# A list of token and weight pairs, 256 scatters each: 96 entries stay scatters, 160 become one-hot matrix products

### What does this kernel compute?

```python
top_p, top_i = jax.lax.top_k(probs, TOP_K)               # N = 16384 tokens, TOP_K = 2, 8 experts
top_p = top_p / jnp.sum(top_p, -1, keepdims=True)
flat_exp = top_i.reshape(-1)
order = jnp.argsort(flat_exp)                            # stable: by expert, then by token
...
within = jnp.arange(N * TOP_K) - offsets[sorted_exp]
keep = within < cap
slot = jnp.where(keep, sorted_exp * cap + within, N_EXP * cap)
tok_id = order // TOP_K
padded_tokens = zeros.at[slot].set(x[tok_id])
padded_probs  = zeros.at[slot].set(top_p.reshape(-1)[order])
padded_ids    = zeros.at[slot].set(tok_id)
exp_out = gelu(exp_in @ moe_w1) @ moe_w2                 # per expert
moe = zeros.at[padded_ids].add(exp_out * padded_probs)
```

### What was edited?

Of the 256 entries (pairs of choice and tile), numbers 0, 3 and 6 of every eight are still scattered by GpSimd: 96. The other 160 go another way. For each, VectorE makes three tiles: twice a 128 by 128 one-hot of the slot's lane, scaled by the token number and by the weight, and a 128 by 270 one-hot of the slot's column. TensorE multiplies them, two products for an entry, and adds all 160 entries up in one accumulation in two PSUM banks. Four sets of tiles go round in a ring. ScalarE then copies the sums into the SBUF tile `made`, which lives on into the next stage. The list in DRAM now begins as zeros, and token numbers are kept as number minus 16384, so that 0 means an empty place. The expert stage adds the list that it read to `made`, puts 16384 back, and names the dump row in empty places, in six VectorE instructions with a wait between most of them where there was one cast.

```diff
+    ENTRIES = [(k, tile) for tile in range(TILES) for k in range(TOPK)]
+    BY_POOL, BY_MATMUL = ENTRIES[0::8] + ENTRIES[3::8] + ENTRIES[6::8], [
+        e for j in (1, 2, 4, 5, 7) for e in ENTRIES[j::8]]
+    HOT_RING = 4
...
+        hot_lane = sb("hot_lane", [P, HOT_RING, 2, P])
+        hot_column = sb("hot_column", [P, HOT_RING, COLS])
+        list_bank = al.ps("list_bank", [P, 2, 512])
...
-            sp.wait_ge(step, STEP_EMPTY)
+            sp.wait_ge(const, 1)
             sp.dma_start(info.rearrange("(p c) z -> p (c z)", p=P), empty[:].rearrange("p c z -> p (c z)")).then_inc(emptied, 16)
...
-            for n in range(TILES * TOPK):
-                tile, k = n // TOPK, n % TOPK
+            for n, (k, tile) in enumerate(BY_POOL):
                 turn = n // SCATTERS_OPEN
                 if n % SCATTERS_OPEN == 0:
                     wait(pool, scattered[turn % 2], 16 * SCATTERS_OPEN * (turn // 2))
                 nc.gpsimd.indirect_dma_start(info, ..., entry[:, k, tile], None, ...)
...
         def _(act):
+            act.wait_ge(all_placed, 1)
+            nc.scalar.copy(made[:].rearrange("p c z -> p z c"), list_bank[:, :, 0:COLS])
...
         def _(pe):
+            for n in range(len(BY_MATMUL)):
+                pe.wait_ge(hot, n + 1)
+                for z in range(2):
+                    ins = nc.tensor.matmul(list_bank[:, z, 0:COLS], hot_lane[:, n % HOT_RING, z], hot_column[:, n % HOT_RING],
+                                           start=(n == 0), stop=(n == len(BY_MATMUL) - 1))
+                ins.then_inc(placed, 1)
+            pe.wait_ge(placed, len(BY_MATMUL))
+            pe.sem_inc(all_placed, 1)
...
         def _(dve):
-            after_last(nc.vector.tensor_scalar(place[:], slot_of[:], COLS - 1.0 / P, None, ALU.mult))
-            after_last(nc.vector.scalar_tensor_tensor(out=slot_f[:], in0=slot_f[:], scalar=1.0 / P, in1=place[:],
+            after_last(nc.vector.tensor_copy(place[:], slot_of[:]))
+            after_last(tt(column[:], slot_f[:], place[:], ALU.subtract))
+            after_last(nc.vector.tensor_scalar(column[:], column[:], 1.0 / P, None, ALU.mult))
+            after_last(nc.vector.scalar_tensor_tensor(out=slot_f[:], in0=place[:], scalar=float(COLS), in1=column[:],
                                                       op0=ALU.mult, op1=ALU.add))
+            after_last(nc.vector.scalar_tensor_tensor(out=column[:], in0=column[:], scalar=1.0, in1=kept[:],
+                                                      op0=ALU.add, op1=ALU.mult))
+            after_last(nc.vector.tensor_scalar(column[:], column[:], -1.0, None, ALU.add))
...
+            for n, (k, tile) in enumerate(BY_MATMUL):
+                wait(dve, placed, n - HOT_RING + 1)
+                at = n % HOT_RING
+                for z in range(2):
+                    nc.vector.tensor_scalar(hot_lane[:, at, z], lane_f[:], place[:, k, tile:tile + 1], entry[:, k, tile, z:z + 1],
+                                            ALU.is_equal, ALU.mult)
+                nc.vector.tensor_scalar(hot_column[:, at], column_f[:], column[:, k, tile:tile + 1], None,
+                                        ALU.is_equal).then_inc(hot, 1)
...
 def expert_stage
+            dve.wait_ge(const, 4)
+            nc.vector.tensor_copy(dump_f[:], dump_i[:]).then_inc(merged, 1)
             dve.wait_ge(listed, 16)
-            nc.vector.tensor_copy(token[:], listing[:, :, 0]).then_inc(token_made, 1)
+            nc.vector.tensor_tensor(listing[:], listing[:], made[:], ALU.add).then_inc(merged, 1)
+            dve.wait_ge(merged, 2)
+            nc.vector.tensor_scalar(vacant[:], listing[:, :, 0], 0.0, None, ALU.is_equal).then_inc(merged, 1)
+            dve.wait_ge(merged, 3)
+            nc.vector.tensor_tensor(vacant[:]..., vacant[:]..., dump_f[:]..., ALU.mult).then_inc(merged, 1)
+            nc.vector.tensor_scalar(token_f[:], listing[:, :, 0], float(TOKENS), None, ALU.add).then_inc(merged, 1)
+            dve.wait_ge(merged, 5)
+            nc.vector.tensor_tensor(token_f[:], token_f[:], vacant[:], ALU.add).then_inc(merged, 1)
+            dve.wait_ge(merged, 6)
+            nc.vector.tensor_copy(token[:], token_f[:]).then_inc(token_made, 1)
```

More of the change, by code:

```diff
@@ L1356, in _, with routing_stage @@
                     turn_norm("norm2", k, n2_sb, n2_done, norm2_made)
-def routing_stage(nc, logits, info, weight_row):
+def routing_stage(nc, logits, info, weight_row, made):
     TILES = TOKENS // P
@@ L1382, in routing_stage @@
         token_i = sb("token_i", [P, TILES], I32)
-        empty_i = sb("empty_i", [P, SB // P], I32)
-        empty_f = sb("empty_f", [P, SB // P])
+        column = sb("column", [P, TOPK, TILES])
+        lane_i = sb("lane_i", [P, P], I32)
+        lane_f = sb("lane_f", [P, P])
+        column_i = sb("column_i", [P, COLS], I32)
+        column_f = sb("column_f", [P, COLS])
+        hot_lane = sb("hot_lane", [P, HOT_RING, 2, P])
+        hot_column = sb("hot_column", [P, HOT_RING, COLS])
         empty = sb("empty", [P, COLS, 2])
@@ L1410, in routing_stage @@
         listed = sem("listed")
+        hot, placed, all_placed = sem("hot"), sem("placed"), sem("all_placed")
         scattered = [sem("scattered0"), sem("scattered1")]
-        CONST = 8 + E
-        STEP_EMPTY, STEP_CHOSEN = 3, 27
+        CONST = 9 + E
+        STEP_CHOSEN = 28
         block = ctx.enter_context(nc.Block())
@@ L1424, in _ @@
             nc.gpsimd.memset(empty[:], 0.0).then_inc(const, 1)
-            nc.gpsimd.iota(empty_i[:], pattern=[[P, SB // P]], base=TOKENS, channel_multiplier=1).then_inc(const, 1)
-            nc.gpsimd.iota(token_i[:], pattern=[[P, TILES]], base=0, channel_multiplier=1).then_inc(const, 1)
+            nc.gpsimd.iota(token_i[:], pattern=[[P, TILES]], base=-TOKENS, channel_multiplier=1).then_inc(const, 1)
+            nc.gpsimd.iota(lane_i[:], pattern=[[1, P]], base=0, channel_multiplier=0).then_inc(const, 1)
+            nc.gpsimd.iota(column_i[:], pattern=[[1, COLS]], base=0, channel_multiplier=0).then_inc(const, 1)
             nc.gpsimd.iota(block_i[:], pattern=[[1, NB]], base=0, channel_multiplier=0).then_inc(const, 1)
@@ L1448, in _ @@
             for done in scattered:
-                pool.wait_ge(done, 16 * TILES * TOPK // 2)
+                pool.wait_ge(done, 16 * len(BY_POOL) // 2)
         @block.scalar
         def _(act):
-            act.wait_ge(step, 11)
+            act.wait_ge(step, 12)
             nc.scalar.activation(prob[:], prob[:], ACT.Exp).then_inc(exped, 1)
+            act.wait_ge(all_placed, 1)
+            nc.scalar.copy(made[:].rearrange("p c z -> p z c"), list_bank[:, :, 0:COLS])
         @block.tensor
@@ L1485, in _ @@
             dve.wait_ge(const, CONST + 1)
-            after_last(nc.vector.tensor_copy(empty_f[:], empty_i[:]))
-            after_last(nc.vector.tensor_copy(empty[:, :, 0].rearrange("p (n j) -> p n j", j=SB // P),
-                                             empty_f[:].unsqueeze(1).to_broadcast([P, NB, SB // P])))
             after_last(nc.vector.tensor_copy(row_f[:], row_i[:]))
-            assert n[0] == STEP_EMPTY
+            after_last(nc.vector.tensor_copy(lane_f[:], lane_i[:]))
+            after_last(nc.vector.tensor_copy(column_f[:], column_i[:]))
+            after_last(nc.vector.memset(place[:], 0.0))
             for k in range(TOPK):
@@ L1500, in _ @@
             after_last(tt(prob[:], prob[:], per_token(line[:]), ALU.subtract))
-            assert n[0] == 11
+            assert n[0] == 12
             dve.wait_ge(exped, 1)
@@ L1558, in _, with expert_stage @@
             after_last(nc.vector.tensor_copy(weight_row[:], expert_f[:]))
-def expert_stage(nc, w, n2, info, weight_row, out):
+            for n, (k, tile) in enumerate(BY_MATMUL):
[6 more added lines that the diff above has]
+                                        ALU.is_equal).then_inc(hot, 1)
+def expert_stage(nc, w, n2, info, weight_row, made, out):
     FC = FFN // P
@@ L1577, in expert_stage @@
         token = sb("token", [P, COLS], I32)
+        token_f = sb("token_f", [P, COLS])
+        vacant = sb("vacant", [P, COLS])
+        dump_i = sb("dump_i", [P, J], I32)
+        dump_f = sb("dump_f", [P, J])
         xe = sb("xe", [P, X_RING, J, H])
@@ L1586, in expert_stage @@
         token_made = sem("token_made")
+        merged = sem("merged")
         const = sem("const")
@@ L1633, in _ @@
             load_weights(0)
+            nc.gpsimd.iota(dump_i[:], pattern=[[P, J]], base=0, channel_multiplier=1).then_inc(const, 1)
             nc.gpsimd.memset(xe[:], 0.0).then_inc(const, 1)
             nc.gpsimd.memset(ident[:], 0.0).then_inc(const, 1)
-            pool.wait_ge(const, 2)
+            pool.wait_ge(const, 3)
             nc.gpsimd.affine_select(out=ident[:], in_=ident[:], compare_op=ALU.not_equal, fill=1.0,
@@ L1674, in _ @@
         def _(dve):
+            dve.wait_ge(const, 4)
+            nc.vector.tensor_copy(dump_f[:], dump_i[:]).then_inc(merged, 1)
```

(17 more changed lines are left out.)

### What did one profiled run look like?

One profiled execution on the slowest core, in us unless ns is written; L12 is line 12 of the kernel. 1 busy time (PEld: TensorE's weight loads), 2 busy tenths in 40 slices (PEclk: granted clock), 3 DMA queues, 4 the chain that ended last, 5 costly groups with the idle time before them and its releaser, 6 DMA issues. The chain is left out here.

```text
span 6722.2 us, 77307 instructions
## 1 busy us (share of the span) xinstructions
PE 6022.6 (90%) x24804; PEld 3844.6 (57%) x24804; DVE 4123.5 (61%) x4999; ACT 3519.3 (52%) x6417; POOL 5282.3 (79%) x4084
## 2 busy tenths in 40 slices
PE   7999999999999999999996999900599999999999
PEld 3444444444444444444444888800488888888888
DVE  6999999999999999999995677730000000000000
ACT  6676767676767676767764788700122222222222
POOL 6999999999999999999997877547555455555554
PEclk9999999999999999999998999955799999999999
DMA  3555555555555454555543344400355666556554
GB/s 125 167 165 166 165 170 164 167 168 169 167 165 170 162 170 164 166 166 170 166 161 105 99 125 123 137 12 1 124 185 181 182 187 187 184 182 180 181 169 132
DMA packets 556867, 1029.83 MB, mean 153 GB/s; under 512 B 82546, under 2 KB 250996, under 8 KB 521904
## 3 DMA queue, kind: packets, MB, share of 16 engines
q1 hardware_dynamic: 441168, 669.34, 30.8%
q0 software_dynamic: 115296, 355.56, 17.5%
HBM read 926.04 MB, written 88.88 MB: 151 GB/s over the span
## 5 line engine op out<-in xcount | busy, mean ns | idle before, releaser
L361 POOL TENSOR_TENSOR m_dbu<-m_du,m_bb 128x1024 f32<-128x1024 f32 x1024 | 2398.0, 2380 | 0.0
L739 PE MATMUL m_y_bank<-m_prod,m_ident 128*128 128x512 f32 x4096 | 1977.0, 612 | 143.5 <-POOL m_prod L370 143.5
L512 ACT ACTIVATE m_decay<-m_delta,m_a_neg 128x512 f32<-128x512 f32 x2048 | 1419.6, 695 | 724.5 <-DVE m_h L622 722.5
L739 PEld LDWEIGHTS m_y_bank<-m_prod,m_ident 128*128 128x128 f32 x4096 | 788.9, 196 | 1123.0 <-issue 906.8
L622 DVE TENSOR_TENSOR_SCAN m_h<-m_decay,m_h_end,m_dbu 128x512 f32<-128x512 f32 x1024 | 1258.9, 1266 | 3.5 <-ACT m_decay L512 2.5
L1682 DVE TENSOR_SCALAR e_ye<-e_ybank,e_listing 128x256 f32<-128x256 f32 x270 | 118.2, 479 | 1817.9 <-PE e_ybank L1716 1817.9
L622 DVE TENSOR_TENSOR_SCAN m_h<-m_decay,m_dbu 128x512 f32<-128x512 f32 x1024 | 1196.6, 1205 | 14.0 <-ACT m_decay L512 13.4
L1668 ACT ACTIVATE e_a<-e_ubank 128x512 f32<-128x512 f32 x540 | 322.5, 597 | 1473.2 <-PE e_ubank L1707 1473.2
L370 POOL TENSOR_TENSOR m_prod<-m_h,m_cb 128x1024 f32<-128x1024 f32 x416 | 989.3, 2378 | 19.2 <-issue 14.6
L1707 PE MATMUL e_ubank<-e_xT,e_w 128*128 128x256 f32 x4320 | 978.2, 380 | 1.3 <-ACT e_xT L1659 1.3
L1716 PE MATMUL e_ybank<-e_w,e_a 128*128 128x256 f32 x4320 | 954.5, 379 | 0.7 <-ACT e_a L1668 0.7
(11 more groups left out here) (198 smaller groups left out, 6430.7 us busy)
## 6 DMA issues: line engine op xcount, KB each, us to landing
m_bb<-rows_bc SPq DMA_DIRECT2D x1024, 256.0 KB, 3.7
m_cv<-rows_bc SPq DMA_DIRECT2D x608, 256.0 KB, 3.9
m_cb<-rows_bc SPq DMA_DIRECT2D x416, 256.0 KB, 3.4
m_xin<-in_x SPq DMA_DIRECT2D x32, 512.0 KB, 5.7
m_xres<-in_x SPq DMA_DIRECT2D x32, 512.0 KB, 5.3
x<-m_xres SPq DMA_DIRECT2D x32, 512.0 KB, 5.9
a_xa<-x SPq DMA_DIRECT2D x64, 256.0 KB, 2.8
a_xr<-x SPq DMA_DIRECT2D x64, 256.0 KB, 3.1
```

Of the source, the lines that this page charges most:

```text
L361: nc.gpsimd.tensor_tensor(dbu[:, slot], du[:, q[1], p * PC:(p + 1) * PC], bb[:, slot].unsqueeze(1).to_broadcast([P, PC, T]), ALU.mult).the ...
L512: nc.scalar.activation(decay[:, cc], delta[:, r, c], ACT.Exp, scale=a_neg[:, c, n:n + 1]).then_inc(decay_done, 1)
L739: ins = nc.tensor.matmul(y_bank[:, cc], ident[:], prod[:, slot, cc], start=False, stop=(n == NS - 1))
```

### How long did it take before?

| what | value |
|---|---|
| time before, median of 3 | 6730.61 us (6730.06 to 6731.73) |
| the profiled execution's own time | 6723.96 us |
| span of the profiled execution | 6722.2 us |
| busy over the span: PE, DVE, ACT, POOL | 90%, 61%, 52%, 79% |
| scatters of the list (L1445), POOL | x256, 250.9 us busy, 133.9 us idle before them |
| first and last scatter begin | 4437.65 us, 4768.01 us |
| next stage's first GpSimd transfer begins | 4774.07 us |

### Faster or slower?

Faster: a run takes 2.7% less time than it did.

| | before | after |
|---|---|---|
| time, median | 6730.34 us (6728.12 to 6731.73) | 6549.77 us (6548.95 to 6551.52) |
| ratio to before | | 0.9732, 95% interval 0.9718 to 0.9747 |
| span of the profiled execution | 6722.2 us | 6548.2 us |
| routing stage's logits begin to load | 4382.03 us | 4386.58 us |
| first scatter begins | 4437.65 us | 4444.06 us |

A forecast was written before the change was run, and what follows sets the result against it. GpSimd's 256 scatters alone were taken to bound the stage, about 331 us; shared by three engines it would take 137 us, with 4 us added: 6730.6 - 331 + 137 + 4 = 6541 us, range 6525 to 6580.

The forecast's parts named there:

- The scatters lie on the path, all of them, and leave it with the change: Routing stage: GpSimd's 256 scatters, beginning every 1.29 us, all lie on the path, about 331 us, while everything else stands idle.
- The size of the stage: Routing stage shared by three engines, each near 120 to 140 us: about 137 us with a 10% allowance, instead of 331.
- the term for TensorE: Two 270-column products an entry, 0.44 us each: 0.87 us an entry, 139 us at a low clock, less at a higher one.
- VectorE at about 0.75 us an entry: VectorE's three tiles for each of 160 entries: 0.27, 0.27 and 0.33 us, less some overlap, 120 us in all.
- The two engines get in each other's way: VectorE and GpSimd hinder each other in the shared stage, judged from a cast of 2.26 us; 10% allowed, about 137 us.
- The forecast's way to 7018 us: Each of VectorE's 480 tile instructions waits out a GpSimd transfer, 0.98 + 0.30 us: stage 614 us; slower given chance 0.01.
- full exclusion of the two engines: VectorE and GpSimd never work at once in the stage: 124 + 120 us, kernel about 6648 us; no chance of its own.
- About 4 us added around the stage: Added on the path: slot arithmetic about 1.5 us, ScalarE's copy about 1 us, merge some 2.5 us, partly hidden; together 4.

### Why was the prediction right, and where a step of it was off?

The main cause, outright: 256 scatters that began 1.29 us apart, 336.4 us from the first to the next stage's first transfer, were the only work on the path. The change leaves 96 of them, which run beside 160 pairs of matrix products, and the products now set the end: TensorE was busy without a gap for 148.2 us, 0.926 us an entry, and the same stretch took 153.6 us. The kernel took 6549.77 instead of 6730.34 us; 6541 had been forecast, with a range of 6525 to 6580.

- **The scatters lie on the path, all of them, and leave it with the change: right.** They were forecast at 331 us of the time before, and the stretch that they fill measured 336.4, to the next stage's start. With the 96 scatters put behind the products instead of beside them the kernel took 6684.48 us, 134.7 us more than the changed one: so the overlap alone is worth 134.7 us.

- **The size of the stage: 137 us forecast instead of 331, a saving of 194; measured 182.9.** These 11 us are the miss of the sum, and they lie in the term for TensorE, which the forecast did not see as the leader. Its 137 us match the scatters' 124 with 10% on top; the products took 148.2. Around them lie 3.6 us from the first scatter to the first product and 1.8 us from the last product to the next stage's first transfer, together the 153.6. The forecast had left these ends out, but before the change too, where the stretch was 336.4 and not 331, so they cancel.
  How TensorE was mispriced: the forecast took a 512-column product at 826 ns from a row marked x4, scaled it to 0.44 us for 270 columns and 0.87 us an entry, 139 us "at that clock", a low one, and expected less once the clock rose. By its own working, an estimate, that is some 70 us at full clock, and TensorE would have led nothing. But the row's four records belong to two products: the code issues that product twice, and an f32 product leaves two records. And its mean mixes two clocks, as the timeline of the kernel before shows:

```profile
4411.77 1.92 PE L1464 MATMUL r_total<-r_chosen,r_ones 128*128 128x512 f32 x2
4413.48 1.08 PE L1462 MATMUL r_within<-r_chosen,r_earlier 128*128 128x512 f32 x2
4414.40 1.02 PE L1464 MATMUL r_total<-r_chosen,r_ones 128*128 128x512 f32 x2
```

  The first product fills 1.71 us up to the start of the next, at a granted clock of 0.50; the second lasts 1.02 us, at 1.00. So at the low clock 512 columns cost 1.71 us, and 270 columns 0.90 us, not 0.44: 289 us for the 320 products, an estimate. The changed kernel's first ten records agree, with 0.47 us each. At full clock the page of before had the price: 978.2 us for 4320 records of the experts' 256-column products, 2160 products, is 0.453 us each, so 0.478 us for 270 columns, 0.955 us an entry and 153 us in all. Measured at the full clock were 0.23 us a record and 0.91 us an entry. That 139 us came near the measured 148.2 is luck: the price was half of what a product costs at the low clock, which happens to be what it costs at the full one, and there the engine ran from 4452 us on.
  The Trainium skill, in FP8 and Floating Point Precision, section TensorE Precision Notes, says that true FP32 takes four passes through the array. An estimate from that is 4 x 270 columns at 2.4 GHz, 0.45 us a product; the trace agrees, with two records of 0.23 us.

- **VectorE at about 0.75 us an entry: right, 0.78 measured.** It did not set the time of the changed kernel. With one of its three tiles left out the kernel took 6549.55 us, the same, and VectorE waited 0.29 us for TensorE at 142 of the 160 entries.

- **"The two engines get in each other's way", 10% allowed: the hindrance is there, only GpSimd pays for it, and it did not set the time.** The scatters began 1.36 us apart instead of 1.29, 6% more, and still ended early: a scatter took 980 ns with nothing beside it, 1061 beside the changed kernel's VectorE, 1206 with VectorE at its full pace, when one product an entry was left out, and 1235 when 32 scatters were left out as well. VectorE does not pay in its pace: its lane tile lasted 364 ns beside the scatters and 344 without them, but in that last kernel its entries came 0.784 us apart beside the scatters, and 0.784 us apart after the last one. The forecast's way to 7018 us, every tile instruction waiting out a scatter, did not come about. The cast of 2.26 us in the kernel before was no measure for this: it ran beside GpSimd's fill and not beside scatters alone, and a cast of the same size with nothing beside it took 0.30 us in the changed kernel. With the scatters out of the way the products still took 148.4 us, so none of the miss comes from here.
  The Trainium skill, SBUF — State Buffer, section Who interferes with whom, says that `tensor_scalar` can take the port pair that VectorE shares with GpSimd, and that whoever is first blocks the other for the whole instruction. The trace agrees that scatters grow beside such instructions, by 0.08 to 0.26 us, less than the 0.33 us of one lane tile. In the other direction it does not: VectorE never waited out a scatter of about 1 us, and full exclusion of the two engines, priced at 6648 us in the forecast, was not seen.

- **About 4 us added around the stage: right, 4.4 measured.** Slot arithmetic and what lies ahead of it cost 1.9 us from the load of the logits to the first scatter, the merge 2.5 us in the next stage; ScalarE's copy of 0.63 us stands at the end of the path, behind the last product, and is in the 153.6 us; it was forecast as perhaps hidden. The merge was forecast as partly hidden behind GpSimd's start. It was not: VectorE waits for GpSimd's last constant before it begins, some 2.7 us (an estimate) after the list had arrived. Whether another order of these waits would hide it was not tried.

- **What the forecast lacked and what did not show in the time:** GpSimd's chain ends close behind TensorE. The last scatter begins at 4573.7 us, and the DRAIN behind it runs from 4576.2 for 7.9 us to 4584.1, against 4595.8 us for the last product, 12 us later. Halving the products alone therefore gave nothing (6551.49 us), since the scatters slowed and that chain came last; halving them and leaving out 32 scatters gave 6526.33 us.

### What carries over to other kernels?

Before a row's mean is used as the price of an instruction, divide its count by the number of instructions that the code issues: an f32 product left two records here, and a mean of one is half its price. Look in the timeline, too, whether the clock changed within the row. When serial work is dealt out to several engines, price each lane by busy time over instructions at the clock that it will have, and put behind each lane what follows it up to the end of the stage, the wait at the end of a GpSimd queue too. An experiment that lightens the leading lane and gives nothing doesn't show that it was not leading: look in its trace at which lane came last, and lighten both.

### What did the runs show of the hardware that was not expected?

GpSimd's DRAIN at the end of the stage, behind scatters that had already landed, took 2.68 us after 256 scatters, 7.905 us after 96 (in four kernels, alone or beside other work), and 5.292 us after 64. The three values stand 2.61 us apart. They don't follow the number of scatters, as the 256 of the kernel before had the shortest wait of all, nor what runs beside them. What sets them was not tried.

```profile
L1366 POOLq DRAIN  x1: 2678/2678/2678, 4770.4 to 4770.4; - x1
```

```profile
L1370 POOLq DRAIN  x1: 7905/7905/7905, 4576.2 to 4576.2; - x1
```

The first line is of the kernel before, the second of the changed one. The other thing is how one-sided the hindrance between VectorE and GpSimd is: scatters grew from 980 to 1206 and 1235 ns with VectorE at its full pace, while VectorE's entries came 0.784 us apart beside the scatters and after them alike.
